# Vision tower: routed-row ranks in the third slot, slice outputs copied by ScalarE, TensorE's first slot reordered, pixel pieces off the iteration's border

## What was changed

It has four parts. The ranks of stage F4 (TensorE's products, VectorE's sum over them and GpSimd's scatter) move from slots 5 and 6 and the end of GpSimd's iteration to slots 2 and 3 and the middle of it, and from the PSUM bank `ps_a1` to `ps_f`. All four copies of the slice outputs `osb` are ScalarE's, where VectorE did two; VectorE's `glb` comes ahead of its moments. TensorE's slot 0 begins with the transposes of `hT` and the two patch steps, where they followed the scores and the output product. ScalarE copies both 96-row pieces of the second third of the pixels, and pieces lie in other slots; ScalarE's copy of `eT` comes at the end of an even slot ahead of that slot's pieces, where it came first in the odd slot after them.

```diff
-    PIECES = 2
-    X_AT = {0: ((0, 1, 1),), 2: ((0, 2, 0),), 3: ((0, 2, 1),), 4: ((1, 0, 0),), 5: ((1, 0, 1),), 7: ((1, 1, 0),)}
+    X_DVE = {2: ((0, 2, 0),), 3: ((0, 2, 1),), 4: ((1, 0, 0),), 5: ((1, 0, 1),)}
+    X_ACT = {0: ((0, 1, 2), (0, 1, 3)), 2: ((0, 2, 2),), 3: ((0, 2, 3),), 4: ((1, 0, 2),), 5: ((1, 0, 3),),
+             6: ((1, 1, 0),), 7: ((1, 1, 1),)}
+    XM_DONE, XM = [2, 2, 4], 4
+    XQ_DONE, XQ = [2, 6, 8], 8
...
@@ -812,6 +815,15 @@
                     rstd("a1", s_a1c, s_a1r, g1)
                 if F3:
                     rstd("f3", s_f3c, s_f3r, f3)
+                if F4:
+                    upto(pool, s_t, 1, f4)
+                    upto(pool, s_id, 1, f4)
+                    upto(pool, s_pos, 1, f4)
+                    pool_pause(f4)
+                    for b in range(GI):
+                        pool.indirect_dma_start(xs_dram, bass.IndirectOffsetOnAxis(ap=pos_i[:, 1 - p, b:b + 1], axis=0),
+                                                ts[:, 1 - p, b, :], None).then_inc(s_scat[1 - p], 16)
+                if F3:
                     upto(pool, s_tn, 1, f3)
                     nc.gpsimd.tensor_tensor(xr[:, :, :], xr[:, :, :], g1_bc[:, :].unsqueeze(1).broadcast_to([S, GI, D]),
                                             ALU.mult).then_inc(s_tg, 1)
@@ -824,14 +836,6 @@
                 if A1:
                     weights(g1, 0)
                     weights(g1, 1)
-                if F4:
-                    upto(pool, s_t, 1, f4)
-                    upto(pool, s_id, 1, f4)
-                    upto(pool, s_pos, 1, f4)
-                    pool_pause(f4)
-                    for b in range(GI):
-                        pool.indirect_dma_start(xs_dram, bass.IndirectOffsetOnAxis(ap=pos_i[:, 1 - p, b:b + 1], axis=0),
-                                                ts[:, 1 - p, b, :], None).then_inc(s_scat[1 - p], 16)
...
@@ -868,8 +872,8 @@
                 s0, n_, n0_ = sum(T_SLOT[:slot]), T_SLOT[slot], T_FIRST[slot]
                 for s in range(s0, s0 + n0_) if half == 0 else range(s0 + n0_, s0 + n_):
                     if s == s0 or s % TAIL == 0:
-                        upto(pe, s_xm, C * PIECES, g, (s // TAIL + 1) * PIECES)
-                        upto(pe, s_xq, C * PIECES, g, (s // TAIL + 1) * PIECES)
+                        upto(pe, s_xm, XM, g, XM_DONE[s // TAIL])
+                        upto(pe, s_xq, XQ, g, XQ_DONE[s // TAIL])
                     mm = nc.tensor.matmul(ps_t[:, 0:GI * NPP], w_tok[0:KP, s, :], xd[0:KP, :, s, :],
                                           start=(s == 0), stop=(s == STEPS - 1))
...
+                    if slot == 0:
+                        if A1:
+                            upto(pe, s_hT, 1, g1)
+                            upto(pe, s_sub1, 2, g1 - 1)
+                            for b in range(GI):
+                                mm = nc.tensor.transpose(ps_a1[0:S, b * D:(b + 1) * D], hT[:, b, :], ident[:, :])
+                            mm.then_inc(s_hps, 1)
+                        if T:
+                            patch_products(i, p, slot, 1)
                     if F2 and slot % 2 == 0:
                         scores(f2, slot // 2, 1 - p)
                     if slot == 0 and F3:
...
-                    if slot == 0 and A1:
-                        upto(pe, s_hT, 1, g1)
-                        upto(pe, s_sub1, 2, g1 - 1)
-                        upto(pe, s_base, 1, i - 1 - 7)
-                        for b in range(GI):
-                            mm = nc.tensor.transpose(ps_a1[0:S, b * D:(b + 1) * D], hT[:, b, :], ident[:, :])
-                        mm.then_inc(s_hps, 1)
                     if F2 and slot % 2 == 1:
                         contexts(f2, slot // 2, 1 - p)
                     if slot == 0:
-                        if T:
-                            patch_products(i, p, slot, 1)
                         if A2:
                             upto(pe, s_w, 2, g2)
-                            upto(pe, s_osb, 2, g2 - 1)
+                            upto(pe, s_osb, 1, g2 - 1)
...
+                    if F4 and slot == 2:
+                        upto(pe, s_oh, 1, f4)
+                        if F1:
+                            upto(pe, s_xaT, 1, f1)
+                        if F3:
+                            upto(pe, s_r3, 1, f3)
+                        upto(pe, s_base, 1, f4 - 1)
+                        upto(pe, s_pos, 1, f4 - 1)
+                        c0, c1 = 0, GI * E
+                        nc.tensor.matmul(ps_f[0:S, c0:c1], triu[:, :], ohb[:, :, :].rearrange("p b e -> p (b e)"),
+                                         start=True, stop=False)
+                        for sh in range(1, GI):
+                            nc.tensor.matmul(ps_f[0:S, c0 + sh * E:c1], ones[0:S, 0:S],
+                                             ohb[:, 0:GI - sh, :].rearrange("p b e -> p (b e)"),
+                                             start=False, stop=(sh == GI - 1))
+                        for b in range(GI):
+                            mm = nc.tensor.matmul(ps_f[0:S, c1:c1 + E], ones[0:S, 0:S], ohb[:, b, :],
+                                                  start=(b == 0), stop=(b == GI - 1))
+                        mm.then_inc(s_rp, 1)
...
@@ -1014,6 +1037,7 @@
                         if F1:
                             upto(pe, s_xaT, 1, f1)
                             upto(pe, s_r3, 1, f3)
+                            upto(pe, s_base, 1, f4)
                             nc.tensor.matmul(ps_f[:, 0:R], wq_aug[:, :], xaT[:, :], start=True, stop=True).then_inc(s_qp, 1)
...
@@ -1050,6 +1074,7 @@
                             mm.then_inc(s_vp, 1)
                     if slot == 6 and F3:
                         upto(pe, s_t, 1, f3)
+                        upto(pe, s_base, 1, f4)
...
-                    if F4 and slot == 5:
-                        upto(pe, s_oh, 1, f4)
-                        if A1:
-                            upto(pe, s_sub1, 2, g1)
...
-                        mm.then_inc(s_rp, 1)
...
             def pixel_columns(g, c, k):
 
-                if c == 0 and k == 0:
+                if c == 0 and k == 2:
                     act.wait_ge(s_x[g % 2], (g // 2 + 1) * 16 * C * GI)
-                if k == 0:
+                if k == (0 if c == 1 else 2):
                     upto(act, s_pt, 8, g - 1, T_DONE[c])
                 px = xbuf[g % 2].rearrange("p (a r n) -> p a r n", r=2, n=PS)
                 dense = xd[:, :, :, :].rearrange("p a s r -> p a r s")
                 n = GI * NPP // 4
                 a0, s0 = k % 2 * n, c * TAIL
-                copy(dense[96:96 + PS, a0:a0 + n, :, s0:s0 + TAIL],
-                     px[32 * c:32 * c + PS, a0:a0 + n, :, STEPS:PS], s_xq)
+                if k < 2:
+                    copy(dense[0:96, a0:a0 + n, :, s0:s0 + TAIL], px[0:96, a0:a0 + n, :, s0:s0 + TAIL], s_xq)
+                else:
+                    copy(dense[96:96 + PS, a0:a0 + n, :, s0:s0 + TAIL],
+                         px[32 * c:32 * c + PS, a0:a0 + n, :, STEPS:PS], s_xq)
 
             def copy(dst, src, s):
                 nc.scalar.activation(dst, src, ACT.Copy).then_inc(s, 1)
 
-            for k in range(PIECES):
-                pixel_columns(0, 0, k)
-            pixel_columns(0, 1, 0)
+            for c, k in ((0, 2), (0, 3), (1, 0), (1, 1)):
+                pixel_columns(0, c, k)
...
-                    if F2 and slot % 2 == 1:
-                        upto(act, s_eTp, GI, f2, slot // 2 + 1)
-                        upto(act, s_cp, GI, f2, slot // 2)
-                        copy(eT[:, :, :], ps_h[0:S, :].rearrange("p (a n) -> p a n", a=2)[:, :, 0:SW], s_eT)
...
                     if slot == 7 and A2:
                         upto(act, s_osp, 1, g2)
                         upto(act, s_oxp, 4, g2 - 1)
-                        for hl in (0, 1):
+                        for hl in range(4):
                             a = nc.scalar.activation(osb[32 * hl:32 * hl + 32, :, hl * DH:(hl + 1) * DH],
                                                      ps_a2[32 * hl:32 * hl + 32, 512:1024].rearrange("p (q n) -> p q n", q=Q),
                                                      ACT.Copy)
@@ -1279,7 +1285,11 @@
...
-                    for ahead, c, k in X_AT.get(slot, ()):
+                    if F2 and slot % 2 == 0:
+                        upto(act, s_eTp, GI, f2, slot // 2 + 1)
+                        upto(act, s_cp, GI, f2, slot // 2)
+                        copy(eT[:, :, :], ps_h[0:S, :].rearrange("p (a n) -> p a n", a=2)[:, :, 0:SW], s_eT)
+                    for ahead, c, k in X_ACT.get(slot, ()):
                         if on(i, -ahead):
                             pixel_columns(i + ahead, c, k)
...
                     if slot == 3:
+                        if F4:
+                            c0, c1 = 0, GI * E
+                            upto(dve, s_rp, 1, f4)
+                            upto(dve, s_base, 1, f4 - 1)
```

(61 more changed lines are left out.)

## The computation

```python
def reference(x, ...):
    # patches of 28x28x3 pixels, one product with W (128 x 2352), class token in front
    h = concat([cls, einsum('bpi,hi->bph', patches, W) + b]) * pos_embed      # (64, 65, 128)

    # slice attention on layernorm(h): 8 heads, 32 slices
    w = softmax((x_mid @ Wslice.T + bslice) / temperature)     # x_mid = xn @ Wx.T + bx
    tok = einsum('bhnd,bhnm->bhmd', fx_mid, w) / (w.sum(2) + 1e-5)   # fx_mid = xn @ Wfx.T + bfx
    out_slice = softmax(q @ k.T * scale) @ v                   # q, k, v from tok
    h = h + einsum('bhmk,bhnm->bhnk', out_slice, w).reshape(...) @ Wout.T + bout

    # transformer block on layernorm(h)
    sa = mha(x) @ Wo + bo                                      # 8 heads of 16
    x = layernorm(x + sa) * g1 + beta1
    idx = argmax(x @ Wg + bg)                                  # the expert of each row
    y = gelu(x @ W1[idx] + b1[idx]) @ W2[idx] + b2[idx]
    return h + layernorm(x + y) * g2 + beta2
```

## Baseline

| what | value |
|---|---|
| time, median of 3 (lowest, highest) | 1063.7 us (1063.17, 1067.12) |
| the profiled execution: its own time, its span | 1065.38 us, 1063.5 us |
| mean granted TensorE clock | 0.852 of full speed |
| busy share: TensorE, VectorE, ScalarE, GpSimd | 81%, 61%, 47%, 31% |
| one full iteration, from the scores of slot 0 to those of the next | 49.9 us (414.54 to 464.45) |
| TensorE idle before the context products (line 912), waiting for ScalarE's `eT` | 37.6 us in 40 waits |
| before the transposes of line 897, waiting for ScalarE's `e` | 26.4 us in 32 waits |
| before the scores (line 887), waiting for VectorE's `cxT` | 17.6 us in 14 waits |
| before the output product (line 940), waiting for VectorE's `glb` | 17.2 us in 13 waits |
| chain of work that ended last, by engine | TensorE 43%, VectorE 21%, issue 11%, ScalarE 11%, GpSimd 8% |

### One profiled run, no edit

The page is one execution under the profiler, slowest core; times in us unless marked ns, Lnnn a source line. Parts: engine busy times, 40 slices in busy tenths (PEclk is TensorE's granted clock), DMA queues, the critical chain, the costliest instruction groups (busy, mean ns, idle before and its releaser), DMA issues.

```text
span 1063.5 us, 21098 instructions
## 1 busy us (share of the span) xinstructions
PE 859.2 (81%) x7434; PEld 698.6 (66%) x7435; DVE 650.7 (61%) x2081; ACT 497.7 (47%) x963; POOL 326.3 (31%) x367
## 2 busy tenths in 40 slices
PE   2588989989889898989888988889788775559881
PEld 1467867766767676777666776768676654458771
DVE  7266457486766758585858576765635354456662
ACT  1235555655555454545464546444342221058770
POOL 6011011030222313141314141322312133439995
PEclk9689998999999898989898989897675555569996
DMA  7775313404040312314040400000000050024334
GB/s 176 185 161 119 78 37 80 91 7 97 1 101 21 84 44 60 70 34 92 12 91 12 98 6 6 7 10 3 11 2 12 9 181 6 8 60 52 54 45 99
DMA packets 75764, 61.73 MB, mean 58 GB/s; under 512 B 8120, under 2 KB 72348, under 8 KB 75484
## 3 DMA queue, kind: packets, MB, share of 16 engines
q1 hardware_dynamic: 64684, 54.58, 21.7%
q0 software_dynamic: 7808, 4.83, 3.5%
q10 hardware_dynamic: 3184, 1.14, 0.6%
HBM read 51.45 MB, written 11.75 MB: 59 GB/s over the span
## 4 chain that ended last, share of the span: by engine, by line
PE 43%; DVE 21%; issue 11%; ACT 11%; POOL 8%; SPq 3%; DMA 2%; POOLq 0%; DVEq 0%; ACTq 0%
PE ps_t L873 7%; PE ps_h L912 3%; PE ps_a L954 3%; POOL rs_m L528 3%; PE ps_a L1029 3%; PE ps_a L925 3%; PE ps_a L1011 3%; PE ps_h L887 2%; ACT xd L1162 2%; ACT eT L1162 2%; DVE bd L1475 2%; PE ps_a L946 2%; POOL rows_by_expert L833 2%; DVE mx L1394 2%; DVE e L1397 2%
## 5 line engine op out<-in xcount | busy, mean ns | idle before, releaser
L873 PE MATMUL ps_t<-xd,w_tok 124*128 124x256 f32 x672 | 205.9, 433 | 18.9 <-DVE xd L1545 18.9
L873 PEld LDWEIGHTS ps_t<-xd,w_tok 124*128 124x128 f32 x672 | 124.3, 203 | 49.3 <-issue 28.2
L840 POOL TENSOR_TENSOR w<-w,mx 65x512 f32<-65x512 f32 x32 | 34.5, 1077 | 378.1 <-DVE mx L1553 378.1
L1162 ACT ACTIVATE xd<-arena 28x896 f32<-28x896 f32 x96 | 106.4, 1114 | 28.8 <-DMA arena<-in_x 27.0
L1394 DVE TENSOR_REDUCE mx<-ps_h 65x8 f32<-65x520 f32 x64 | 44.3, 693 | 75.3 <-PE ps_h L887 75.3
L1196 ACT ACTIVATE e<-e 65x520 f32<-65x520 f32 x64 | 40.6, 635 | 92.1 <-DVE e L1397 91.8
L1545 DVE COPY xd<-arena 96x896 f32<-96x896 f32 x96 | 63.8, 672 | 21.6 <-DMA beta_bc<-in_L_ffn_beta 10.3
L925 PE MATMUL ps_a<-wT,osb 128*128 128x65 f32 x512 | 76.5, 299 | 0.0
L925 PEld LDWEIGHTS ps_a<-wT,osb 128*128 128x128 f32 x512 | 73.9, 218 | 1.9 <-ACT oxT L1162 0.8
L897 PE MATMUL ps_h<-ident,e 65*65 65x65 f32 x512 | 49.3, 248 | 26.7 <-ACT e L1196 26.4
L833 POOL DMA_INDIRECT rows_by_expert<-ts,pos_i x64 | 63.3, 989 | 24.1 <-issue 24.1
(11 more groups left out here) (242 smaller groups left out, 2027.5 us busy)
## 6 DMA issues: line engine op xcount, KB each, us to landing
arena<-in_x SPq DMA_DIRECT2D x192, 196.0 KB
osb<-rows_by_expert SPq DMA_DIRECT2D x40, 66.0 KB, 1.9
h_rows<-h SPq DMA_DIRECT2D x16, 130.0 KB
out<-h_rows SPq DMA_DIRECT2D x1, 2080.0 KB, 8.2
arena<-in_L_ffn_W SPq DMA_DIRECT2D x1, 2048.0 KB, 8.7
arena<-in_L_tok_W SPq DMA_DIRECT2D x1, 1176.0 KB, 5.6
h_rows<-hT_all SPq DMA_DIRECT2D x2, 512.0 KB
rows_by_expert<-ts,pos_i POOLq DMA_INDIRECT x64, 2.2
```

What stands on the lines that cost most here:

```text
L873: mm = nc.tensor.matmul(ps_t[:, 0:GI * NPP], w_tok[0:KP, s, :], xd[0:KP, :, s, :], start=(s == 0), stop=(s == STEPS - 1))
L1162: nc.scalar.activation(dst, src, ACT.Copy).then_inc(s, 1)
```

## On the chip

The kernel now needs 3.0% less time.

| | before | after |
|---|---|---|
| time, median of 4 executions each | 1064.3 us (1063.17 to 1067.12) | 1035.08 us (1027.62 to 1056.56) |
| ratio to before, 95% interval | | 0.970 (0.962 to 0.978) |
| the profiled execution, its span | 1065.38 us, 1063.5 us | 1027.62 us, 1025.8 us |
| mean granted TensorE clock of that execution | 0.852 | 0.865 |

The changed kernel is faster by about 32 us by the ratio and 29 us by the medians. Where executions of a kernel lie over 1.5% above its fastest, the ratio leaves them out and the median does not. Its executions spread more than those before, and the times follow the granted clock: 1027.62 us at 0.865, 1030.51 at 0.860, 1039.64 at 0.847, 1056.56 at 0.828. The profiled execution is the fastest of them, so its trace shows a gain of 37.7 us.

What follows compares the result with a forecast made beforehand. The prediction took TensorE, busy about 90% of a full iteration, to bound the loop. It summed 3 + 1 + 1.5 - 0.7 - 0.8 = 4 us per full iteration, 40 us over ten, plus 9 us: 1015 us, between 985 and 1046.

Steps and rivals of the forecast that it cites:

- The border is cleared: At the iteration border, TensorE's waits for VectorE before scores and output product, about 3 us idle, would go.
- The pixel piece that the forecast counted at this place: A pixel piece taken out of VectorE's list at the iteration border, counted toward the 3 us there.
- `eT` ahead of the pixel piece: ScalarE's eT copy goes ahead of a 1.10 us pixel piece; about 1.5 us per full iteration come back.
- New waits: TensorE waits 0.7 us for one-hot rows in the third slot; ScalarE's added copies delay wT and exponentials 0.8 us.
- The sum of the idle terms: Per full iteration, savings at the border and eT less the new waits: 3 + 1.5 - 0.7 - 0.8 us.
- The clock: Behind the border's gap the granted clock was 0.50; without the gap, about 1 us more per full iteration.
- Partly filled iterations: About 1.5 us gained in each of six partly filled iterations, 9 us together.
- the 49 us forecast: Whole predicted gain: 4 us per full iteration, 40 us over ten, plus 9 us in six partly filled ones.

## Looking back

### Why the prediction was right, and where its sum was off

The main cause of the measured gain is that TensorE no longer stands idle at the border of the iterations and ahead of the context products: over ten iterations its idle time fell from 57.7 to 26.0 us, 31.7 of the 37.7 us that the profiled execution, the fastest of four, gained. At the same granted clock, 0.93, full iterations were idle for 5.0 to 6.2 us before and are for 2.7 us after. The forecast was 1015 us with 985 to 1046 us as its range; the median is 1035 us.

- *The border is cleared by taking work out of VectorE's list and giving TensorE other work in the gap (about 3 us an iteration).* The waits for VectorE's `cxT` ahead of the scores and `glb` ahead of the output product fell from 34.8 to 4.2 us in all, and from 26.3 us to none over the ten iterations. For `cxT` either part is enough by itself, with the rest of the change in place. With the ranks and the scatter put back into the last slots, `cxT` ends as late as before, 3.4 us after TensorE's last product of the iteration begins, but the transposes and patch steps keep TensorE busy until then (the `cxT` wait is 6.0 us in all, the kernel takes 1048.0 us). With TensorE's first slot put back into its old order, `cxT` is done before that product ends (3.5 us in all, 1037.7 us). Undoing both together was not run. For `glb` the rows show the reason: before, the two slice copies (1.4 us) and the moments stood between `cxT` and `glb`, which ended 2.3 us behind it; now it ends 0.1 us behind. This part was not undone alone. The pixel piece that the forecast counted at this place stood behind `glb` (at 466.48 us).
- *`eT` ahead of the pixel piece (1.5 us an iteration).* This held. With that copy alone put back behind the pieces the wait rose from 15.8 to 32.2 us and the time to 1056.4 us, and an iteration at full clock stands idle for 4.2 us instead of 2.7, which is the forecast's 1.5 us. The place of one copy of 0.60 us is thus worth some 20 us, where the forecast had 15 us over ten iterations: between the profiled executions 7.9 us of it are idle time in the ten iterations, and 14.7 us busy time at a lower clock.
- *New waits (0.7 us for the one-hot rows, 0.8 us for ScalarE's added copies).* The first was 1.0 us in full iterations and 23.2 us in all. Of the second, nothing showed at `wT` or `osb` (1.3 and 1.1 us in the whole run), but the wait for the exponentials `e` rose from 6.6 to 11.3 us over the ten iterations, 0.5 us each; that ScalarE's copies did it is not shown.
- *The sum of the idle terms, 3 + 1.5 - 0.7 - 0.8 = 3.0 us,* is close to what the trace has, 31.7 us over ten iterations. By the waits of these iterations the terms were 2.6, 2.0, 0.9 and 0.5 us, so the closeness is in part luck: their misses cancel.
- *The clock (1 us an iteration).* This step was too simple. It took the low clock for a thing of the border's gap that goes with it. The profiled execution got 0.64 us an iteration (busy time 435.5 to 429.1 us over ten), others less: their times are 1030.5 and 1039.6 us at mean clocks of 0.860 and 0.847, against 0.865. The stretch at half clock did not go but moved to the first slots, where waits of 0.8 to 1.0 us remained and where TensorE is busy for all of it.
- *Partly filled iterations (9 us gained).* This term failed: outside the ten iterations the profiled execution lost 0.4 us in all. The first six iterations lost 1.2 us, the first two without patch products gained 2.7, the drain after them lost 1.5 and the experts' part 0.4. In the drain the scatter stood ahead of `xr` on GpSimd with nothing else to do; `xr` came 11.8 us after the last output product instead of 5.4, and 7.2 us with only that order put back.

So of the 49 us forecast the profiled execution lacks 11.3 us: 9.4 outside the ten iterations and 1.9 in them, where the clock gave less than forecast. The other executions lack more, at lower mean clocks. That the clock was the limit of what was left was shown directly: with the rank products at the end of slot 2 idle time fell to 1.7 us an iteration and the time did not move (1032.0 us), since nine of ten iterations had about 10 us near half clock; with one useless product of 0.65 us added ahead of the wait for `e`, all ten ran at 1.00 and the kernel took 983.9 us. Whether the wait that this shortened (0.78 to 0.35 us) or the added work did it was not told apart. The Trainium skill, "TensorE: Matmul & The Clock Gate", section "HAM oscillation — how this bites in real kernels", describes a loop that waits for a DMA in every pass, some 3 to 5 us, and pays for the slower clock in every pass. These traces agree in that the price came in nine of ten passes, 4.5 us each (47.6 against 43.1 us), but the wait ahead of it was only 0.78 us.

### What to carry to other kernels

Split each iteration into TensorE's idle time and its busy time before sizing a change, and compare the busy time with that of an iteration at full clock: a busy time that differs between equal iterations is clock, and it can take back all that a shorter wait gives. Compare idle times only between iterations at one clock. When two parts of a change may each be enough, undoing one at a time shows neither. On an engine that runs its list in order, put the copy that another engine waits for ahead of copies that nobody waits for yet. Check the drain by itself, since an order that costs nothing in a full iteration can stand on the path when nothing else is left.

### What the runs showed of the hardware

A wait of under 1 us was followed by a long stretch at half clock. With a wait of 0.78 us in slot 0, the granted clock fell from 1.00 (2.4 GHz) to 0.50 (1.2 GHz) behind it for some 10 us in nine of ten iterations, although TensorE was busy all that time; in the tenth, with the same wait, it stayed at 1.00. With the wait cut to 0.35 us by an added product it stayed at 1.00 in ten iterations on end. The changed kernel with the same waits did both too: in one trace, iterations idle for 2.7 us ran at 0.93, 0.96 and 1.00 and took 47.3, 45.7 and 44.2 us. The Trainium skill, "TensorE: Matmul & The Clock Gate", section "Part 1: The HAM clock gate (the "warmup" mystery)", says that the number of products that run at the lower clock when a kernel starts varies from run to run of the same kernel. The runs here show such a variation over the whole kernel, with executions of the changed kernel from 1027.6 to 1039.6 us at mean clocks of 0.865 to 0.847.
